# Normalising a query tile with a two-tensor instruction on VectorE

### Which function is being tuned?

```python
def _layernorm(x, axis=-1, eps=1e-05):
    m = jnp.mean(x, axis=axis, keepdims=True)
    v = jnp.var(x, axis=axis, keepdims=True)
    return (x - m) / jnp.sqrt(v + eps)
...
x = x + attn_a(_layernorm(x), WQ, WK, WV, WO)
x = x + ffn(_layernorm(x), W_r, W_k, W_v, mu_r, mu_k)
x = x + attn_b(_layernorm(x), W_q, W_k, W_v, W_o)   # with rotary
x = x + ffn(_layernorm(x), W_r, W_k, W_v, mu_r, mu_k)
```

### What was edited?

The instruction with one tensor and two per-row scalars (mean, rstd) becomes one with two tensors and one scalar: the second tensor is the rstd column, read again for each of the 128 elements of its row. Inputs, outputs, order and semaphores stay as they were.

```diff
-                dve.tensor_scalar(xn[which][:, t * P:(t + 1) * P], x[:, t * P:(t + 1) * P], mv[which][:, t, 0:1],
-                                  rstd[which][:, t:t + 1], ALU.subtract, ALU.mult).then_inc(ln_done[which], 1)
+                tile = slice(t * P, (t + 1) * P)
+                dve.scalar_tensor_tensor(out=xn[which][:, tile], in0=x[:, tile], scalar=mv[which][:, t, 0:1],
+                                         in1=rstd[which][:, t:t + 1].broadcast_to([P, P]),
+                                         op0=ALU.subtract, op1=ALU.mult).then_inc(ln_done[which], 1)
```

### What does the profiler show before the change?

One profiled execution on the slowest core, in us unless ns is written; L12 is line 12 of the kernel. 1 busy time (PEld: TensorE's weight loads), 2 busy tenths in 40 slices (PEclk: granted clock), 3 DMA queues, 4 the chain that ended last, 5 costly groups with the idle time before them and its releaser, 6 DMA issues.

```text
span 786.6 us, 16875 instructions
## 1 busy us (share of the span) xinstructions
PE 664.7 (85%) x5440; PEld 300.2 (38%) x5440; DVE 617.3 (78%) x2562; ACT 499.2 (63%) x1074; POOL 400.9 (51%) x696
## 2 busy tenths in 40 slices
PE   3588998989898998889697996979969799899874
PEld 1123344434343444334243342434424344344342
DVE  4488797969879796979979799797988979688612
ACT  1247776858677785657565685756847567576830
POOL 3044545554545555664655546555565655644431
PEclk9999899989899998979899897988979899799996
DMA  6432313141121313222132320323213233311020
GB/s 197 140 102 63 122 43 103 42 122 43 55 91 43 122 44 120 72 83 69 42 122 69 102 70 22 122 69 103 69 40 108 66 116 77 102 43 42 24 73 14
DMA packets 52439, 62.36 MB, mean 79 GB/s; under 512 B 5120, under 2 KB 38784, under 8 KB 52224
## 3 DMA queue, kind: packets, MB, share of 16 engines
q1 hardware_dynamic: 52352, 61.30, 26.9%
HBM read 29.03 MB, written 27.26 MB: 72 GB/s over the span
## 4 chain that ended last, share of the span: by engine, by line
PE 61%; DVE 22%; issue 6%; ACT 4%; SPq 3%; DMA 2%; POOL 1%; ACTq 0%; DVEq 0%; POOLq 0%
PE pv L393 16%; PE p L361 12%; DVE xn L763 11%; DVE spill L698 8%; PE shared L465 6%; PE p L377 6%; PE shared L421 5%; PE shared L473 4%; SPq L305 3%; PE shared L426 2%; PE shared L441 2%; DMA aug<-nmax_t 2%; PE shared L480 2%; PE shared L432 2%; PE shared L414 1%
## 5 line engine op out<-in xcount | busy, mean ns | idle before, releaser
L698 DVE CUSTOM_DVE_ANT_0 spill<-p,causal 128x128 bf16<-128x128 f32 (+3 forms) x1024 | 440.0, 485 | 116.8 <-PE p L361 101.3
L548 ACT ACTIVATE probs<-p 128x512 f32<-128x512 f32 (+2 forms) x768 | 363.4, 525 | 127.3 <-PE p L377 121.7
L361 PE MATMUL p<-aug 48*128 48x128 bf16 (+3 forms) x1024 | 240.6, 319 | 60.9 <-DVE rmax L698 47.9
L377 PE MATMUL p<-aug 51*128 51x512 bf16 (+3 forms) x1024 | 233.2, 315 | 4.9 <-DMA aug<-nmax_t 4.0
L926 POOL TENSOR_SCALAR_AFFINE_SELECT probs<-probs 128x512 f32<-128x512 f32 x256 | 163.9, 645 | 126.8 <-ACT probs L548 126.7
L393 PE MATMUL pv<-probs,v_aug 128*32 128x512 f32 (+3 forms) x2048 | 200.2, 464 | 0.0
L361 PEld LDWEIGHTS p<-aug 48*128 48x128 bf16 x1024 | 71.2, 96 | 244.8 <-DVE rmax L698 122.6
L698 DVE DVE_READ_ACCUMULATOR2_ANT rmax<- 128x1 f32 x1024 | 84.0, 82 | 0.0
L377 PEld LDWEIGHTS p<-aug 51*128 51x128 bf16 x1024 | 73.4, 95 | 23.1 <-DMA aug<-nmax_t 8.2
L393 PEld LDWEIGHTS pv<-probs,v_aug 128*32 128x32 f32 x2048 | 40.9, 109 | 54.7 <-issue 46.6
L465 PE MATMUL shared<-fx,w_mix 128*128 128x512 f32 x64 | 50.9, 941 | 2.0 <-ACT fx L603 1.5
(11 more groups left out here) (70 smaller groups left out, 699.2 us busy)
## 6 DMA issues: line engine op xcount, KB each, us to landing
aug<-terms SPq DMA_DIRECT2D x128, 192.0 KB, 3.5
terms<-parts SPq DMA_DIRECT2D x32, 384.0 KB, 3.5
terms<-parts SPq DMA_DIRECT2D x32, 256.0 KB, 3.3
terms<-parts SPq DMA_DIRECT2D x32, 128.0 KB, 3.4
aug<-nmax_t SPq DMA_DIRECT2D x256, 3.0 KB
qk_sw<-qk SPq DMA_DIRECT2D x16, 256.0 KB, 3.6
x_sb<-in_x SPq DMA_DIRECT2D x7, 256.0 KB, 6.6
out<-x_sb SPq DMA_DIRECT2D x7, 256.0 KB, 3.2
```

The source lines that it names most:

```text
L361: last = pe.matmul(out[:, n_, :], aug[row:row + TERM_ROWS, 0, pair, qt * P:(qt + 1) * P], aug[row:row + TERM_ROWS, 1, pair, 0:length], sta ...
L377: last = pe.matmul(p2[:, i % RING, m * width:(m + 1) * width], aug[row:row + AUG_ROWS, 1, pair, kt * P:(kt + 1) * P], aug[row:row + AUG_RO ...
L548: act.activation(dst, src, ACT.Exp).then_inc(exp_done, 1)
L698: last = dve.tensor_tensor_reduce(out=spill[:, g % 2, GH * P * (qt * (qt + 1) // 2) + j * length:GH * P * (qt * (qt + 1) // 2) + (j + 1) * ...
```

### How long did it take before?

| | before |
|---|---|
| time, median of 3 runs | 789.03 us (786.05 to 792.02) |
| profiled execution, its time / its span | 788.71 us / 786.6 us |
| TensorE (PE) busy | 664.7 us, 85% of the span |
| VectorE (DVE) busy | 617.3 us, 78% |
| ScalarE (ACT) busy | 499.2 us, 63% |
| GpSimd (POOL) busy | 400.9 us, 51% |
| TensorE's granted clock, mean | 0.916 of full speed |

### What was expected?

It took VectorE's normalising, stalled behind GpSimd, to be in the way although TensorE is busier. Up to 54 us leaving VectorE, with reopened gaps and spared low-clock matmuls, counted as 51 us: 789 - 51 = 738 us, 8 in 10 between 717 and 760.

### Did it help?

Change in run time: +0.83%.

The kernel after takes 795.46 us (median of 17 runs, 792.74 to 800.17) against 789.03 us before: ratio 1.0083, 95% interval 1.0067 to 1.0098. It is slower by 0.8%, where 738 us had been forecast.

What follows compares the result with a forecast made beforehand.

Steps and rivals of the forecast that it cites:

- Normalising is in TensorE's way: Normalising line on VectorE: said to hold 11% of the span in the chain of waits, nearly all its 90.7 us busy.
- its excess is a stall behind GpSimd: Normalising tiles: four took 5.49 us while GpSimd ran a 2.34 us product; read as a stall, not arithmetic.
- the 36 us forecast for 128 tiles: Normalising on VectorE: about 0.28 us a tile, 128 x 0.285 = 36 us, so up to 54 us leave VectorE.
- that a two-tensor form does not wait: Normalising on VectorE: turning the instruction into the two-tensor kind was to remove the stall, up to 54 us of VectorE time.
- The rival named in the prediction: New form stalls behind GpSimd like the old; 90.7 us stay, time 789 us or a little more; no separate chance given.
- the band within 1%: Whole kernel: the outcome that its time changes by no more than 1%, given a chance of 0.05.
- The row maximum: VectorE instruction said to read two tensors of the tile's size in 285 ns, used as the price of a tile.
- The rotary product on VectorE: Product of two SBUF tensors, 128x512, averaging 688 ns, cited as showing no stretch like the normalising tiles.
- 51 us for a stall that vanishes: Whole kernel: gain counted after up to 54 us leave VectorE, some gaps reopen and some low-clock matmuls are spared.
- the clock, which it named: TensorE: shorter gaps should spare some of the low-clock matmuls that follow them; no separate size given.

### Why was the prediction wrong?

It forecast 738 us, 6% faster. The kernel took 795.46 us, 0.8% slower than before (ratio 1.0083, interval 1.0067 to 1.0098).

**What was right.** Normalising is in TensorE's way, and its excess is a stall behind GpSimd. With one of the instruction's two tensors read from PSUM, and so no stall, the four tiles of each changed group took 1.12 to 1.13 us in place of up to 5.68 us, all tiles together 36.4 us, and the kernel 717 us (the normalisation itself was left out in that run). So the 36 us forecast for 128 tiles is the price of tiles that do not wait.

**The step that failed: that a two-tensor form does not wait.** This is the main cause of the outcome. The new instruction reads x and rstd from SBUF, and with both tensors there it waited for GpSimd instructions that read SBUF: beside a 2.34 us product on GpSimd the first tile took 2.44 us and ended 0.15 us behind it, while with one of the tensors in PSUM each of 112 tiles took 336 to 354 ns, the 28 beside the same product included. So one wait was exchanged for another of the same length, and VectorE's 90.7 us for this line became 93.7 us instead of the 36 us forecast. The rival named in the prediction, that the new form stalls as the old one does because both tensors lie in SBUF, is what happened; the band within 1%, in which its time lies, had been given 5%.

The Trainium skill, "SBUF — State Buffer", section "Who interferes with whom", says that a VectorE instruction with two SBUF inputs contends with a GpSimd instruction that reads SBUF, and not with one that only writes it. The runs agree: with fills of 1.80 us in place of product and sum, four tiles of the new form took 1.13 us within one fill.

One difference no run separates: the tiles that were held read rstd as a column repeated along the row, and no trace shows a VectorE instruction on two whole tensors behind a long read of GpSimd's. VectorE's rotary product, on two whole tensors, did make a mask of GpSimd wait (below).

**Why the rows did not warn of it.** Two rows were taken as proof that two tensors run free.
- The row maximum, 285 ns for 128x128, has one tensor in PSUM and one in SBUF. It is the other kind of instruction, and could never show the wait.
- The rotary product on VectorE does read two tensors from SBUF, and averaged 688 ns without a stretch. But GpSimd was never well into a long instruction when it began. In 8 of its 16 runs a mask began about 0.35 us into it, and it was GpSimd that waited: that mask took 0.83 us, where masks take 0.65 us on average. In 7, a short cast on GpSimd had 0.09 us left; in the last, GpSimd began 0.04 us after it. A duration without a stretch proves nothing until one has looked at who came first and how long the other one took.

**Why it became slower.** A tile that has waited ends 0.15 us behind GpSimd, where the old form ended 0.08 us behind. The work is cut into 16 units, eight for each layer, with two groups of four tiles each, and in most groups two to four tiles wait. So a group grows by about 0.2 us: in a first-layer unit from 1.55 to 1.76 us and from 2.93 to 3.13 us, in a second-layer unit the first group from 5.49 to 5.68 us. The tail goes with the number of elements: on half the columns it was 0.08 us again, and the kernel took 787.67 us (ratio to before 0.998, interval 0.9956 to 1.0004), though free tiles are shorter there too.

How this adds up to 6.4 us is shown only in part. The spans of the two profiled executions are 5.2 us apart, and 4.2 us of that arose in five steps ahead of the rotary work, each of a unit's length: from one first group to the next they took 42.86, 43.73, 44.00, 42.49 and 44.18 us before, and 43.91, 44.09, 44.39, 44.18 and 44.84 us after. Two of them grew by 0.36 and 0.39 us, about what their two groups grew by. The two that grew most, by 1.05 and 1.69 us, also fell from a mean granted clock of 0.96 to 0.92 (a mean of stretches at 1.2 and at 2.4 GHz); on half the columns they had 0.96 again. The first of the two, before, after and on half the columns (the last three columns are the mean granted clock, DMA share and GB/s):

```profile
112.60:155.40 42.80, 39.10 (x341) 18.00 (x341) 35.89 (x159) 31.02 (x68) 22.41 (x43) 0.96 0.25 76
```

```profile
113.00:157.00 44.00, 39.90 (x343) 18.64 (x342) 36.54 (x161) 31.15 (x69) 22.56 (x43) 0.92 0.25 74
```

```profile
111.50:153.90 42.40, 38.93 (x341) 18.04 (x341) 35.83 (x159) 31.02 (x68) 22.35 (x43) 0.96 0.26 77
```

The next six steps, in which GpSimd has the rotary work, are 1.5 us longer in all, the single ones between 0.7 us shorter and 1.4 us longer, and the stretch behind them is 0.8 us shorter. There the second group did not grow evenly: 2.63 us became 2.79 us in one unit and 1.78 us in another. So the loss is not the same 0.4 us in each of 16 units.

The Trainium skill, "VectorE: DVE Perf Modes", section "Mode 2×_2P — use both read ports for one tensor", says that a one-tensor instruction with its tensor and its result in SBUF handles two elements at a time over both ports, and one with two tensors does not. The two tails, 0.08 and 0.15 us, agree, and so does the half tile of the new form, with 0.08 us. That the two forms do not wait alike is measured: with fills on GpSimd four tiles took 3.79 us in the old form and 1.13 us in the new.

**What the sum left out.** It allowed 51 us for a stall that vanishes, and gave the clock, which it named, no price of its own. Where the stall did vanish, the time fell by 78.5 us from that of the changed kernel (795.46 to 716.96 us). The busy time of the normalising line fell by 57 us. With the shorter gaps TensorE's clock rose, and its busy time fell from 664.7 to 639.2 us at the same count of matmuls; the two falls together are more than 78.5 us, so they overlap and are not to be added. These lines of the kernel after show a gap and what follows it, with the timeline first and then busy time by stretch (in the column PEclk 0.50 is 1.2 GHz and 1.00 is 2.4 GHz):

```profile
350.96 0.66 PE L458 MATMUL shared<-ident,xn 128*128 128x128 f32 x4 [1.43 <-DVE xn L764]
...
352.46 3.61 PE L465 MATMUL shared<-fx,w_mix 128*128 128x512 f32 x4
...
core 0: us, PE busy (x) PEld busy (x) DVE busy (x) ACT busy (x) POOL busy (x), PEclk, DMA share, GB/s
...
352.50:355.50 3.00, 3.00 (x4) 1.11 (x4) 1.32 (x6) 1.90 (x5) 2.47 (x3) 0.50 0.55 156
```

After TensorE had been idle for 1.43 us behind the normalising, the four matmuls of the feed-forward block ran at a granted clock of 0.50, 1.2 GHz, and took 3.61 us. In the run with one tensor from PSUM the same stage, here of the next unit, has a clock of 1.00:

```profile
360.63 1.96 PE L465 MATMUL shared<-fx,w_mix 128*128 128x512 f32 x4
...
360.00:364.00 4.00, 3.86 (x23) 1.21 (x21) 2.92 (x16) 3.56 (x9) 3.62 (x5) 1.00 0.55 131
```

Over all units, these four matmuls took 1.96 us, wholly at 1.00, in 14 of 16 with one tensor from PSUM, in 5 of 16 in the kernel after.

### What carries over to other kernels?

Before a VectorE instruction is changed to escape a stall behind GpSimd, count its tensors in SBUF. In these traces the form with both there waited for GpSimd instructions that read SBUF, and the one-tensor form with input and output in SBUF waited also for those that only write; what ran free had one of two tensors in PSUM. An instruction that shows no stretch is evidence only if GpSimd was already reading when it began; otherwise look whether GpSimd's instruction was the one that grew. And where such a stall goes, TensorE's clock may rise too, so such a gain is easily sized too small: here a line that gave up 57 us came with 78.5 us less time.

### What did the runs show of the hardware that was not expected?

- A held instruction seems to do nearly all of its fixed work while it waits: a free tile of the new form takes 337 to 352 ns, yet a held one ends 0.15 us (new form) or 0.08 us (old form) behind GpSimd's instruction.
- The old form, though its tail is half as long, gained almost nothing where nobody held it: four free tiles of 128 elements took 1.12 us against 1.14 us in the new form.
- The holding goes both ways: GpSimd's rotary sum averaged 2.39 us beside the old form, 2.45 us beside the new, and 2.34 us beside the new form on half tiles.
- Taking a wait away can bring a collision elsewhere. With the fills, the first group of the second-layer units fell from 3.79 us (old form) to 1.13 us (new form), but their second group rose from between 1.87 and 2.52 us to between 3.13 and 3.43 us, as it now met other GpSimd instructions; the new form was ahead by only 5.9 us (771.28 against 777.14 us).
